# Two attention layers, a gated feed-forward and a third attention on 8 cores: new engine orders, feed-forward weights in six released transfers

## The edit

All three orders and the slots of TensorE's units are written anew. Partial maxima `mm` get a third buffer. The two transfers of feed-forward weights become six of 512 KB; piece n (0 to 5) is issued once all exponentials of step n are done. In the plans `-` is before and `+` after, cut to their first and last parts.

```diff
+FF_CUTS, FF_FROM = 4, 0
-        mm = sb("mm", [P, 2, 2, HP, 2])
+        mm = sb("mm", [P, 3, 2, HP, 2])
         PE_PLAN = """
-            T1.0.0@3 T1.0.1@1 tops.0@0 KP.0.0@3 T1.1.0@0 T1.1.1@1 QP@2 KP.0.1@3 QS.0@2 VP.0@0 S.0.2@1 S.0.0@3 VP.1@0 S.0.1@2 S.1.0@1 KP.1.0@3 S.0.3@0
-            KP.1.1@2 S.1.1@1 QS.1@0 QM.0@3 S.1.2@1 S.1.3@0
-            ST.0.0
-            ST.0.1 VP.2@1 S.2.0@0 PV.0.0
-            ST.0.2 QM.1@1 tops.1@0 PV.0.1
-            ST.0.3 S.2.1@1 VP.3@0 S.2.2@1
...
-            ST.7.3 PV.7.0 PV.7.1 O.0.1@0 PV.7.2
...
-            N.1.0 FF.1.3@0 LT.0@2 YT.0@1 N.1.1 N.1.2 N.1.3 LV.0@1 LS.1@2 LT.1@1 YT.1@0 LV.1@2"""
+            T1.0.1@1 T1.0.0@2 tops.0@0 KP.0.0@3 T1.1.1@2 T1.1.0@0 QP@1 KP.0.1@2 QS.0@1 VP.0@3 S.0.0@2 S.1.0@0 VP.1@1 S.0.2@3 S.1.2@2 S.0.1@0 KP.1.0@1 S.0.3@3
+            KP.1.1@0 VP.2@2 S.1.1@3 S.1.3@1 tops.1@0 QS.1@2 VP.3@3 QM.0@1 S.2.0@0 QM.1@3 S.2.1@1
+            ST.0.0 S.2.2@0 ST.0.1 S.3.1@1 S.2.3@0 ST.0.2 PV.0.0 ST.0.3 S.3.0@1 PV.0.1
...
+            ST.7.0 S2.0.0@0 PV.6.2 S2.0.1@1 ST.7.1 PV.6.3 QM2.0.0@0 ST.7.2 QM2.0.1@1 ST2.0.0@0 PV.7.0 ST2.0.1@1 ST.7.3
...
+            FF.1.0@1 FF.1.2@0 LS.0@1 N.1.0 FF.1.3@2 N.1.1 N.1.2 N.1.3 YT.0@0 LT.0@1 LS.1@2 YT.1@1 LT.1@0 LV.0@2 LV.1@1"""
         ACT_ORDER = plan("""
-            E.7.3 T3.0 G.0.0 T2.1 Q2P.1 L1G Q2S.1.1 G.0.1 QM2.1.0 ST2.1.0 ST2.1.1 G.0.2 G.0.3 T3.1 L1V G.1.0 G.1.1 LE.0 G.1.2 G.1.3 LT.0 LE.1 LT.1
-            YT.1 LQ.0 LQ.1 LN.0 LN.1""")
+            E.7.0 E.7.1 E.7.2 ST2.0.0 ST2.0.1 E.7.3 L1G T2.1 T3.0 Q2P.1 G.0.0 Q2S.1.1 G.0.1 QM2.1.0 QM2.1.1 ST2.1.0 ST2.1.1 L1V G.0.2 G.0.3 T3.1 G.1.0 X3.0 G.1.1
+            G.1.2 G.1.3 LE.0 X3.1 LT.0 YT.0 LE.1 YT.1 LT.1 LQ.0 LQ.1 LN.0 LN.1""")
         DVE_ORDER = plan("""
-            T3.1 X3.0 H.1.0 LS.0 H.1.1 H.1.2 YT.0 H.1.3 X3.1 LV.0 LS.1 LV.1 LN.1""")
+            H.0.2 O.1.1 H.0.3 T3.1 H.1.0 H.1.1 H.1.2 H.1.3 LS.0 LS.1 T3.0 LV.0 LV.1 LN.1""")
...
-            eng.dma_start(wff1[:, :, :], chunks(a["Wff1"])).then_inc(w_in["wff1"], 16)
-            eng.dma_start(wff2[:, :, :], chunks(a["Wff2"])).then_inc(w_in["wff2"], 16)
+            def after_step(k):
+                eng.wait_ge(exp_done, st_unit(k + 1, 0))
+            for n in range(FF_CUTS):
+                after_step(FF_FROM + n)
+                c, cut = n // 2, slice(F * (n % 2), F * (n % 2) + F)
+                eng.dma_start(wff1[:, c, cut], chunks(a["Wff1"])[:, c, cut]).then_inc(w_in["wff1"], 16)
+            for c in range(2):
+                after_step(FF_FROM + FF_CUTS + c)
+                cut = slice(FC // 2 * c, FC // 2 * c + FC // 2)
+                eng.dma_start(wff2[:, cut, :], chunks(a["Wff2"])[:, cut, :]).then_inc(w_in["wff2"], 16)
...
-                eng.wait_ge(w_in["wff1"], 16)
+                eng.wait_ge(w_in["wff1"], 16 * FF_CUTS)
-                    eng.wait_ge(w_in["wff2"], 16)
+                    eng.wait_ge(w_in["wff2"], 16 * 2)
...
-                eng.tensor_reduce(mm[:, k % 2, blk, q, :], ps[:, bank(u):bank(u) + 2, :], AX.X, ALU.max).then_inc(slot_of(u), 1)
+                eng.tensor_reduce(mm[:, k % 3, blk, q, :], ps[:, bank(u):bank(u) + 2, :], AX.X, ALU.max).then_inc(slot_of(u), 1)
```

More of the change, by code:

```diff
@@ L190, in build @@
         PE_PLAN = """
-            T1.0.0@3 T1.0.1@1 tops.0@0 KP.0.0@3 T1.1.0@0 T1.1.1@1 QP@2 KP.0.1@3 QS.0@2 VP.0@0 S.0.2@1 S.0.0@3 VP.1@0 S.0.1@2 S.1.0@1 KP.1.0@3 S.0.3@0
-            KP.1.1@2 S.1.1@1 QS.1@0 QM.0@3 S.1.2@1 S.1.3@0
-            ST.0.0
-            ST.0.1 VP.2@1 S.2.0@0 PV.0.0
-            ST.0.2 QM.1@1 tops.1@0 PV.0.1
-            ST.0.3 S.2.1@1 VP.3@0 S.2.2@1
[L197 to L223, removed]
-            ST.7.3 PV.7.0 PV.7.1 O.0.1@0 PV.7.2
-            attended PV.7.3 O.1.0@0 T3.0@1 L1G@2 FF.0.0@0 T2.1@1 Q2P.1@1 N.0.0 Q2S.1.0@2 Q2S.1.1@1 S2.1.0@2 S2.1.1@0 FF.0.1@1 QM2.1.0@2 QM2.1.1@0
@@ L226, in build @@
-            ST2.1.0@1 ST2.1.1@2 FF.0.2@0 PV2.1.0@2 PV2.1.1@1 N.0.1 N.0.2 O.1.1@0 FF.0.3@2 L1V@0 T3.1@1 N.0.3 FF.1.0@1 FF.1.1@0 LS.0@2 FF.1.2@1
-            N.1.0 FF.1.3@0 LT.0@2 YT.0@1 N.1.1 N.1.2 N.1.3 LV.0@1 LS.1@2 LT.1@1 YT.1@0 LV.1@2"""
-        ACT_ORDER = plan("""
[L230 to L261, removed]
-            E.7.3 T3.0 G.0.0 T2.1 Q2P.1 L1G Q2S.1.1 G.0.1 QM2.1.0 ST2.1.0 ST2.1.1 G.0.2 G.0.3 T3.1 L1V G.1.0 G.1.1 LE.0 G.1.2 G.1.3 LT.0 LE.1 LT.1
-            YT.1 LQ.0 LQ.1 LN.0 LN.1""")
@@ L265, in build @@
-        DVE_ORDER = plan("""
[L266 to L270, removed]
-            T3.1 X3.0 H.1.0 LS.0 H.1.1 H.1.2 YT.0 H.1.3 X3.1 LV.0 LS.1 LV.1 LN.1""")
+            T1.0.1@1 T1.0.0@2 tops.0@0 KP.0.0@3 T1.1.1@2 T1.1.0@0 QP@1 KP.0.1@2 QS.0@1 VP.0@3 S.0.0@2 S.1.0@0 VP.1@1 S.0.2@3 S.1.2@2 S.0.1@0 KP.1.0@1 S.0.3@3
@@ new lines, in build @@
+            KP.1.1@0 VP.2@2 S.1.1@3 S.1.3@1 tops.1@0 QS.1@2 VP.3@3 QM.0@1 S.2.0@0 QM.1@3 S.2.1@1
+            ST.0.0 S.2.2@0 ST.0.1 S.3.1@1 S.2.3@0 ST.0.2 PV.0.0 ST.0.3 S.3.0@1 PV.0.1
+            ST.1.0 S.3.2@0 PV.0.2 ST.1.1 S.3.3@1 PV.0.3 QM.2@0 ST.1.2 S.4.0@1 S.4.1@0 ST.1.3 PV.1.0 PV.1.1
+            ST.2.0 S.5.1@1 PV.1.2 QM.3@0 ST.2.1 PV.1.3 S.4.2@1 ST.2.2 S.4.3@0 PV.2.0 ST.2.3 S.5.2@1 PV.2.1
+            ST.3.0 S.5.0@0 PV.2.2 ST.3.1 QM.4@1 PV.2.3 ST.3.2 S.5.3@0 K2P@1 ST.3.3 PV.3.0 PV.3.1 S.6.1@1
@@ new lines, in build @@
+            ST.4.0 PV.3.2 S.6.0@0 ST.4.1 PV.3.3 S.6.2@1 ST.4.2 QM.5@0 PV.4.0 PV.4.1 S.6.3@0 ST.4.3 O.0.0@1
+            ST.5.0 V2@0 S.7.1@1 ST.5.1 PV.4.2 PV.4.3 K2S@0 S.7.0@1 ST.5.2 PV.5.0 QM.6@0 ST.5.3 T2.0@1 PV.5.1
+            ST.6.0 S.7.2@0 Q2P.0@1 ST.6.1 S.7.3@0 PV.5.2 PV.5.3 ST.6.2 Q2S.0.1@1 Q2S.0.0@0 ST.6.3 QM.7@1 PV.6.0 PV.6.1
+            ST.7.0 S2.0.0@0 PV.6.2 S2.0.1@1 ST.7.1 PV.6.3 QM2.0.0@0 ST.7.2 QM2.0.1@1 ST2.0.0@0 PV.7.0 ST2.0.1@1 ST.7.3
+            attended PV.7.1 PV2.0.0@2 L1K.0@0 PV2.0.1@2 PV.7.2 PV.7.3 O.0.1@0 O.1.0@2 L1K.1@0 L1G@1 T2.1@2 T3.0@1 Q2P.1@2 FF.0.0@1 Q2S.1.0@0 Q2S.1.1@2 S2.1.0@0
@@ new lines, in build @@
+            S2.1.1@2 FF.0.1@1 QM2.1.0@0 QM2.1.1@2 N.0.0 ST2.1.0@2 ST2.1.1@1 L1V@0 PV2.1.0@2 PV2.1.1@1 FF.0.2@0 O.1.1@2 N.0.1 FF.0.3@0 N.0.2 T3.1@1 N.0.3 FF.1.1@2
+            FF.1.0@1 FF.1.2@0 LS.0@1 N.1.0 FF.1.3@2 N.1.1 N.1.2 N.1.3 YT.0@0 LT.0@1 LS.1@2 YT.1@1 LT.1@0 LV.0@2 LV.1@1"""
+        ACT_ORDER = plan("""
+            normed KP.0.0 T1.1.0 QP KP.0.1 QS.0 squares.1 VP.0 VP.1 KP.1.0 KP.1.1 VP.2 QS.1 VP.3 QM.0 QM.1
+            E.0.0 E.0.1 E.0.2 E.0.3
+            E.1.0 E.1.1 QM.2 E.1.2 E.1.3
+            E.2.0 QM.3 E.2.1 E.2.2 E.2.3
+            E.3.0 E.3.1 E.3.2 K2P E.3.3
+            E.4.0 E.4.1 QM.5 E.4.2 E.4.3
+            E.5.0 V2 E.5.1 K2S E.5.2 E.5.3
+            E.6.0 Q2P.0 E.6.1 E.6.2 Q2S.0.0 E.6.3
+            E.7.0 E.7.1 E.7.2 ST2.0.0 ST2.0.1 E.7.3 L1G T2.1 T3.0 Q2P.1 G.0.0 Q2S.1.1 G.0.1 QM2.1.0 QM2.1.1 ST2.1.0 ST2.1.1 L1V G.0.2 G.0.3 T3.1 G.1.0 X3.0 G.1.1
+            G.1.2 G.1.3 LE.0 X3.1 LT.0 YT.0 LE.1 YT.1 LT.1 LQ.0 LQ.1 LN.0 LN.1""")
@@ new lines, in build @@
+        DVE_ORDER = plan("""
+            T1.0.1 T1.0.0 normed tops.0 T1.1.1 KP.0.0 QP KP.0.1 S.0.0 S.1.0 S.0.2 S.0.1 S.1.2 KP.1.0 S.0.3 KP.1.1 UF.0 S.1.1 S.1.3 tops.1 S.2.0 S.2.1 S.2.2 S.3.1
+            S.2.3 S.3.0 S.3.2 S.3.3
+            OC.0 S.4.0 S.4.1 S.5.1 TO.0
+            OC.1 S.4.2 S.4.3 S.5.2 S.5.0 QM.4 TO.1
+            OC.2 S.5.3 K2P TA.0.0.0 TO.2 S.6.1 LN.0 S.6.0
+            OC.3 S.6.2 TO.3 TA.0.0.1 S.6.3 O.0.0 UF.1 S.7.1
+            OC.4 ON.0.0 S.7.0 QM.6 T2.0 S.7.2 TO.4 Q2P.0 S.7.3 Q2S.0.1
+            OC.5 QM.7 S2.0.0 S2.0.1 QM2.0.0
+            OC.6 QM2.0.1 TO.5 TO.6 PV2.0.0 TO2.0.0 L1K.0 TA.0.1.0 PV2.0.1 TO2.0.1 TA.0.1.1
+            OC.7 TA.1.0.0 TO.7 TA.1.0.1 O.0.1 O.1.0 ON.0.1 T2.1 Q2P.1 L1K.1 Q2S.1.0 H.0.0 S2.1.0 S2.1.1 H.0.1 PV2.1.0 TO2.1.0 PV2.1.1 TO2.1.1 TA.1.1.0 TA.1.1.1
+            H.0.2 O.1.1 H.0.3 T3.1 H.1.0 H.1.1 H.1.2 H.1.3 LS.0 LS.1 T3.0 LV.0 LV.1 LN.1""")
@@ L1136, in S_ @@
                         eng.wait_ge(m_ready, k - 1)
-                    eng.tensor_tensor(mx[:, k % 2, :, :], mm[:, k % 2, 0, :, :], mm[:, k % 2, 1, :, :], ALU.max).then_inc(max_done, 1)
+                    eng.tensor_tensor(mx[:, k % 2, :, :], mm[:, k % 3, 0, :, :], mm[:, k % 3, 1, :, :], ALU.max).then_inc(max_done, 1)
             def divided(out, v, r, done):
```

## The computation

```python
def attention(x, ctx, Wq, Wkv, Wo, bo):            # 16 heads of 16, scale 1/8
    q = x @ Wq; k, v = split(ctx @ Wkv, 2)
    return batch_to_heads(softmax(q @ k.T * SCALE) @ v) @ Wo + bo
x = attention(ln(x, ln1), ln(x, ln1), Wq1, Wkv1, Wo1, bo1) + x      # self-attention, 1024 tokens
x = attention(ln(x, ln2), ctx, Wq2, Wkv2, Wo2, bo2) + x             # 77 context tokens
lin, gelu = split(ln(x, ln3) @ Wff1 + bff1, 2)                      # 256 -> 2 x 1024
x = (lin * gelu * sigmoid(1.702 * gelu)) @ Wff2 + bff2 + x
# second module: one head of 256 over the same 77 context tokens
out = rms_norm(softmax((x Wq.T + bq)(ctx Wk.T + bk).T / 16) (ctx Wv.T + bv) Wfc.T + bfc + x, norm_w)
```

## Baseline

| | us |
|---|---|
| time, median of 3 runs | 150.15 (149.08 to 151.02) |
| span of the profiled execution, slowest core | 148.0 (all cores 144.3 to 148.0) |
| TensorE matmul busy | 128.5 (87%) |
| VectorE busy | 90.6 (61%) |
| ScalarE busy | 85.5 (58%) |
| GpSimd busy | 30.2 (20%) |
| 3 MB of feed-forward weights, issue to landing | 13.8 (2 MB), 15.9 (1 MB) |

### Profiler output for the unedited kernel

How to read it: one execution, slowest core, us unless ns; L and a number is a source line. 1 busy time by engine, 2 the same in 40 slices (tenths; PEclk the granted TensorE clock), 3 DMA queues, 4 the chain that set the end, 5 groups by cost and what they waited for, 6 DMA issues and landing times.

```text
span 148.0 us, 3802 instructions; the slowest of 8 cores (144.3 to 148.0 us)
## 1 busy us (share of the span) xinstructions
PE 128.5 (87%) x1500; PEld 87.3 (59%) x1500; DVE 90.6 (61%) x197; ACT 85.5 (58%) x152; POOL 30.2 (20%) x73
## 2 busy tenths in 40 slices
PE   6996998987987984998999869999887979999960
PEld 2352764335653543455666647768675867999830
DVE  4574556895689993799695866766357166231431
ACT  3527466256776783687796868825416911374543
POOL 7323038045622100101230010013200003000031
PEclk9999999999999998699999999999999999999998
DMA  3787133049999995000000000000000000000002
GB/s 111 187 211 232 39 101 95 4 111 139 231 268 303 296 286 190 3 4 0 4 0 4 0 0 4 4 0 0 2 4 0 4 0 0 0 4 0 0 2 71
DMA packets 8529, 10.79 MB, mean 73 GB/s; under 512 B 1216, under 2 KB 7744, under 8 KB 8256
## 3 DMA queue, kind: packets, MB, share of 16 engines
q1 hardware_dynamic: 7968, 9.94, 24.5%
q0 software_dynamic: 256, 0.52, 1.4%
q10 hardware_dynamic: 288, 0.08, 0.3%
HBM read 8.71 MB, written 0.26 MB: 61 GB/s over the span
## 4 chain that ended last, share of the span: by engine, by line
PE 53%; DVE 16%; issue 11%; DMA 6%; ACT 5%; POOL 4%; SPq 2%; DVEq 0%; POOLq 0%; ACTq 0%
PE ps L496 24%; DVE mm L1131 10%; PE ps L654 6%; DMA wq<-in_Wq 4%; PE ps L756 4%; PE ps L607 4%; PE ps L634 3%; DMA kst<-khi 2%; PE ps L665 2%; ACT probs L926 1%; POOL kst L398 1%; PE ps L725 1%; SPq L326 1%; PE ps L752 1%; PE ps L696 1%
## 5 line engine op out<-in xcount | busy, mean ns | idle before, releaser
L926 ACT ACTIVATE probs<-ps,unfit 128x512 f32<-128x512 f32 x64 | 40.0, 684 | 13.6 <-PE ps L634 12.2
L1131 DVE TENSOR_REDUCE mm<-ps 128x2 f32<-128x1024 f32 x32 | 38.3, 1217 | 9.6 <-PE ps L607 9.3
L654 PE MATMUL ps<-probs,v 128*32 128x128 f32 x512 | 20.4, 284 | 0.2 <-DVE outT L1179 0.2
L634 PE MATMUL ps<-qm,kst 64*128 64x128 f16 x256 | 13.3, 223 | 4.1 <-issue 2.3
L496 PE MATMUL ps<-tok,wff 128*128 128x128 f32 x128 | 15.8, 277 | 0.0
L654 PEld LDWEIGHTS ps<-probs,v 128*32 128x32 f32 x512 | 12.7, 111 | 4.7 <-issue 2.9
L496 PEld LDWEIGHTS ps<-tok,wff 128*128 128x128 f32 x128 | 14.9, 192 | 0.2
L634 PEld LDWEIGHTS ps<-qm,kst 64*128 64x128 f16 x256 | 7.9, 96 | 10.7 <-issue 5.7
L607 PE MATMUL ps<-kst,qst 64*128 64x512 f16 x64 | 12.5, 397 | 1.8 <-DVE mm L1131 0.7
L796 PE MATMUL ps<-ones_b 128*128 128x512 bf16 x40 | 12.7, 468 | 1.2 <-POOL ones_b L394 1.2
L961 ACT ACTIVATE kst<-ps,cols 128x128 f32<-128x128 f32 x16 | 5.0, 363 | 13.7 <-PE ps L496 13.7
(11 more groups left out here) (182 smaller groups left out, 205.7 us busy)
## 6 DMA issues: line engine op xcount, KB each, us to landing
wff<-in_Wff SPq DMA_DIRECT2D x1, 2048.0 KB, 13.8
x<-in_x SPq DMA_DIRECT2D x4, 256.0 KB, 3.8
wkv<-in_Wkv SPq DMA_DIRECT2D x4, 256.0 KB, 5.3
kst<-khi SPq DMA_DIRECT2D x16, 64.0 KB, 2.5
wff<-in_Wff SPq DMA_DIRECT2D x1, 1024.0 KB, 15.9
rows<-in_rows SPq DMA_DIRECT2D x1, 640.0 KB, 7.8
wq<-in_Wq SPq DMA_DIRECT2D x2, 256.0 KB, 5.8
kst<-klo POOLq DMA_DIRECT2D x8, 64.0 KB, 2.8
```

Of the source, the lines that this page charges most:

```text
L634: mm_ = eng.matmul(ps[:, ST_BANKS[(n + t) % len(ST_BANKS)], P * kc:P * kc + P], kst[r, p, key:key + P], qm[r, k % 2, q, :], start=True, st ...
L654: mm_ = eng.matmul(ps[VPAD * h:VPAD * h + VPAD, PV, P * (k % 2):P * (k % 2) + P], v1[:, key, HG * G + h, :], probs[:, half, h, P * kc:P * ...
L926: eng.activation(probs[:, half, 2 * q + t, :], ps[:, ST_BANKS[n % len(ST_BANKS)], :], ACT.Exp, scale=unfit[:, 0:1]).then_inc(exp_done, 1)
L1131: eng.tensor_reduce(mm[:, k % 2, blk, q, :], ps[:, bank(u):bank(u) + 2, :], AX.X, ALU.max).then_inc(slot_of(u), 1)
```

## On the chip

New time over old: 0.9733, so faster.

| | before | after |
|---|---|---|
| time, median us | 150.59 (149.08 to 151.22, 4 runs) | 146.00 (145.67 to 146.49, 4 runs) |
| ratio, 95% interval | | 0.9733 (0.9683 to 0.9783) |
| span of the profiled execution, slowest core | 148.0 | 144.7 (all cores 141.5 to 144.7) |
| device time of the profiled execution | not on record | 146.49 |
| TensorE / VectorE / ScalarE busy | 128.5 / 90.6 / 85.5 | 129.0 / 91.3 / 82.4 |

A forecast was written before the change was run, and what follows sets the result against it. TensorE was taken to set the pace from the first exponential at 33.8 us to the end. Stall, new order and end summed as 150.15 - 2.5 - 1.0 + 0.5 = 147.15, say 147.2 us; range 145.2 to 150.2 us.

The forecast's parts named there:

- The stall: TensorE on core 4 idles 2.27 us before 57.52 us, instructions late behind two large transfers; 2.5 us gained, 3.3 at most.
- The limit of 3.3 us: Most that removing the stall could gain: core 0 ends 3.3 us before core 4, the slowest.
- Why six pieces help: Feed-forward weights, each piece released by an attention step, are never long ahead of an instruction fetch; late release costs nothing.
- The new order: VectorE's reductions move ahead of the first exponential, leaving less for 40 to 52 us; TensorE idles 1.5 there, 1 us gained.
- The end: LV.0 moves to just ahead of LV.1; GpSimd's 0.72 us product now runs just before two 0.55 us powers: 0.5 us lost.

## Review

### Why the prediction was right, and where its sum was off

**Main cause.** The two large weight transfers delayed TensorE's instructions, and the time is that of the slowest core, which pays the largest such delay. With the six released transfers alone, on the old orders, the kernel took 147.01 us against 150.53: 3.5 us by the medians and 3.2 us by the ratio, where the whole change gives 4.6 us by the medians and 4.0 us by its ratio (0.9733 of 150.59). The new orders alone took 148.57 us, 2.0 us less than before. Together they give 146.00 us, not 145.0: on top of the released transfers the orders are worth 1.0 us by the medians and 0.8 us by the ratios, 0.9785 and 0.9733, whose intervals overlap.

**The stall (predicted: 2.5 us, at most 3.3).** The prediction read an idle time of 2.27 us of TensorE on core 4, with no releaser and behind full DMA engines, as instructions that arrive late. That was right, and ScalarE and VectorE did wait for it:

```profile
57.84 1.26 ACT L926 ACTIVATE probs<-ps,unfit 128x512 f32<-128x512 f32 x2 [2.56 <-PE ps L634]
58.18 1.22 DVE L1131 TENSOR_REDUCE mm<-ps 128x2 f32<-128x1024 f32 x1 [2.46 <-PE ps L607]
```

The term was up to 1.0 us small: over the new orders the release is worth 2.6 us (2.3 by the ratios), over the old ones 3.5 (3.2 by the ratio). The limit of 3.3 us came from one execution, core 4 against core 0, and core 0 had a stall of 0.71 us itself. The metric takes the worst of eight cores each time, and that core changes: in six other executions of before the slowest was core 7, 2, 3, 4, 3 and 3. That the stall is TensorE waiting for its own program is shown by three things. Putting 28 more matmuls with their loads, 56 instructions, ahead of it in TensorE's program moved the stall by 27 matmuls with their loads, to another unit. And the trace records the blocks on a queue of their own: 12 packets of about 16 KB, where TensorE has 3,000 matmuls and loads. Before, core 3, which did not stall, took up such a block between 52 and 53 us:

```profile
q8 instruction: 1, 0.02, 6.8%
```

Core 4 took up its block only between 55 and 56 us (at 55.1 us), beside 235 packets of the weights' queue, and TensorE went on at 57.52 us:

```profile
q1 hardware_dynamic: 235, 0.31, 88.5%
q8 instruction: 1, 0.02, 5.5%
```

And the two go together on every core: at all 31 stalls of 0.5 us or more between 54 and 59 us, in before and the four variants that had them, TensorE went on 2.2 to 2.9 us after the start of such a packet (1.2 to 1.6 us after its end). So a stall is a packet that started late.

The Trainium skill, Runtime: NRT & Kernel Launch, section Instruction fetch mechanics, says that each sequencer refills its instruction memory in 16 KiB blocks of 256 instructions over a DMA queue of its own. The trace agrees (12 packets of about 16 KB, a stall that moves with the count of instructions). It also calls the cost of crossing a block mostly hidden. Here that holds only while the DMA engines have room: behind full ones 0.7 to 3.0 us were not hidden. The measurement decides.

**Why six pieces help (predicted: in six pieces, each released by an attention step, the weights are never long ahead of a fetch).** The step joined two things, and the runs part them. Six pieces issued without a wait took 148.67 us, like the two transfers (148.57 us). Two transfers that do wait for a step took 146.81 us (ratio 0.9704, against 0.9733 for the whole change). It is the release that pays: with it the DMA engines of core 4 are busy for 31% of the stretch from 52 to 64 us. The pieces do the rest of what the traces show: two released transfers left a stall of 0.6 to 2.0 us on five cores, six released pieces one of 0.72 us on one core. The times don't resolve that difference. That the weights are not needed until about 100 us was right: their first matmul starts at 103.3 us on core 4 after, and no wait for them shows.

**The new order (predicted: 1 us).** The size on top of the transfers agrees, 147.01 to 146.00 us, but by luck, and the runs don't resolve it from nothing. The prediction took the stretch from 40 to 52 us, where TensorE idled 1.5 us, as the place and limit of the gain. On core 4 TensorE still idles 1.4 us in that stretch. In fact all attention steps were packed: on core 0 the 64 exponentials start within 48.7 instead of 60.0 us, beginning 6.3 us later, and the part behind them grew by 3.4 us, from 51.5 to 54.9 us. The prediction did not foresee the clock. TensorE of core 4 now waits between 38.7 and 42 us for VectorE (1.06, 0.52 and 0.68 us) and at 87 us for ScalarE (2.20 us), which does the two exponentials of the second attention before the last ones of the first. Behind these waits the granted clock is at its lower level, 0.50, from 42 to 47 and from 89 to 95 us. With matmuls put into the first gap alone, the clock of core 4 stayed at 1.00 there and the kernel took 145.40 us: 0.6 us less by the medians, with ratios whose intervals overlap, and with new stalls of 0.5 to 1.4 us on five cores that took part of it back. In the same execution the second fall did not come on core 0, though it waited as long (2.21 us) as the others. From its last exponential to the end it took 53.5 us, and the five cores with the long fall 56.2 to 56.4 us: the second fall costs 2.7 to 2.9 us on those five. On the other two cores it was shorter, and they took 54.7 us. (In the whole change core 0 had a shorter fall; by the same measure 1.4 of the 3.4 us by which its last part grew are the clock, 54.9 - 53.5.) So the new orders are worth more than 1 us as long as the clock holds: that core 0 ended at 139.0 us, where the best core with the released transfers on the old orders, at a clock of 0.998, ended at 143.2 us. The 4.2 us between them are an estimate of the orders' gain, from one core of one execution each; the clock takes most of it back.

**The end (predicted: 0.5 us lost by the last attention's product moving to the end).** The direction was right, the size less than half of it: on core 0 from the start of the copy of the last feed-forward output to the end of the last scaling it is 6.1 us after and 5.9 us before, 0.2 us lost. GpSimd's product and two powers now follow one another, with the second power 0.18 us behind the first. But before, the first power had to wait 1.91 us for ScalarE, long after the product, so less was displaced than counted.

**The sum.** 2.5 + 1.0 - 0.5 = 3.0 us were predicted. Measured parts are 2.6 to 3.5, 1.0 to 2.0 and -0.2 us by the medians, and 4.0 us (ratio) to 4.6 us (medians) together. The kernel took 146.0 us against a forecast of 147.2, inside the range. The term that was mis-sized is the stall, and the step that was missing is the clock: the new order gained more than was counted (about 4 us, by the estimate above) and lost most of it by the clock, which was not in the sum at all.

**Not settled.** How long a block waits for a given queue of transfers, and whether TensorE's request stands behind all queued packets, the runs do not show. Why the second fall of the clock spares a core now and then they do not show either, and a kernel with the second gap filled was not run. The third buffer of maxima was not tried by itself.

### What to carry to other kernels

An idle time of an engine with no releaser, in the middle of equal instructions, while or just after the DMA engines are full, points to its instructions. Look at when the instruction queue's packet starts, and compare all cores, since the worst core sets the time. Transfers that are needed late can be released by the progress of the work rather than queued early: that was worth 2.6 to 3.5 us here, with no computation changed. And an order that packs one stretch tighter can cost elsewhere through the clock (2.7 us on most cores here), so read the granted clock by stretch after every reordering, and compare cores that had a fall with cores that had none.

### What was not expected of the hardware

- Behind full DMA engines (about 270 to 380 GB/s) TensorE stood still 0.7 to 3.0 us for a block of its program. It did so on all eight cores when its order was packed (the new orders with two transfers), and on four of eight by 0.7 us or more with the looser old order. The wait can outlast the transfers: with two released transfers core 2 stood still 1.96 us, mostly with the DMA engines 12% busy.
- Such a stall can be paid twice. With six unreleased pieces, on core 5, the granted clock was 1.00 until 59 us and 0.50 from 60 us on, after an idle time of 2.24 us. With two unreleased transfers on the new orders the clock fell to 0.50 behind four of the eight cores' stalls (1.72, 1.78, 1.92 and 2.22 us), and not behind others of 1.95 and 1.97 us.
- Equal waits need not bring equal clocks: behind a wait of 2.21 us for ScalarE in one execution the clock stayed at 1.00 on one core and fell on the other seven, which cost five of them 2.7 to 2.9 us.
- Released pieces of 512 KB are not quite free of it. With the gap filled, five of eight cores stalled 0.5 to 1.4 us near 49 us, where the earlier weights and the first piece had just been moved, and the whole change shows 0.72 us on one core at 81 us.
